# Linear attention reads its state in products of 144 columns, takes its roots ahead of the values, and the second layer's low weight halves are made in the first expert stage

### What is the reference?

```python
# second layer's attention: 16 heads of 8, per batch
q = softplus(l2_normalize(q)); k = softplus(l2_normalize(k))
kv = einsum('bhnd,bhnc->bhdc', k, v) * scale
ksum = sum(k, axis=2) + EPS
norm = 1.0 / einsum('bhnd,bhd->bhn', q, ksum)
out = einsum('bhnd,bhdc,bhn->bhnc', q, kv, norm)

# experts, in both layers (here the second's): one expert counts for each token
h = relu(x @ W1[e] + b1[e]); y = h @ W2[e] + b2[e]; g = silu(gate * y)
```

### Which lines change?

There are three parts. (1) The read of the state is one product of 144 columns (128 of the state and 16 of the sums of k) for each of the four 128-token tiles, where it was one of 128 and one of 16. Its results lie in two banks, the second of which also held nothing but results before; the first holds the state as well. So VectorE's result takes one reciprocal and two multiplications of half the size, follows the reciprocal directly, and stands ahead of the norms; the next state waits for the result and no longer for the reciprocal alone. (2) ScalarE takes the roots of b+1 ahead of the copy of the values of b. (3) The low halves of the second layer's weights, made one per batch in the linear attention, are made one per two steps in the first expert stage: GpSimd casts each weight into a spare buffer, SyncE loads it in float32, VectorE subtracts, SyncE stores the half to memory, and two transfers bring all of them back once the first layer's sum is done. VectorE's loop over the steps of the first expert stage is unrolled.

```diff
--- before.py
+++ after.py
@@ -68,6 +68,8 @@
 
     rows_d = [nc.dram_tensor(f"sorted_rows_{l}", (SLOTS, ROW), F16, kind="Internal").ap() for l in range(2)]
     y_d = [nc.dram_tensor(f"experts_y_{l}", (NT * P, D), F32, kind="Internal").ap() for l in range(2)]
+
+    lo_d = nc.dram_tensor("second_layer_low", (2, E, P, FF), F16, kind="Internal").ap()
 
     with ExitStack() as ctx:
         def sb(name, shape, dt):
@@ -162,6 +164,11 @@
 
         w_in = h16[:, :, :, :, :].rearrange("p a b c n -> p (a b c n)").bitcast(F32).rearrange("p (s n) -> p s n", n=FF)
 
+
+        part_in = tv[:, 0:2 * FF].rearrange("p (s n) -> p s n", s=2)
+        part_hi = tv[:, 2 * FF:4 * FF].bitcast(F16).rearrange("p (s n) -> p s n", s=4)
+        part_lo = sb("part_lo", [P, 4, FF], F16)
+
         scratch = start_f32
 
 
@@ -189,19 +196,21 @@
         BESIDE = 3
         assert 2 * BESIDE + E == NB - 2
 
-        NAMES = ["w_in0", "w_in1", "w_hi", "w_lo",
+        NAMES = ["w_hi",
                  "stats", "norm_step", "newton", "rstd", "xn", "hi", "lo", "xt", "xts", "logits", "lg", "onehot", "routed", "rank",
                  "scat0", "scat1", "scat2", "scat3",
                  "up", "h", "h_hi", "h_hi_v", "h_lo", "down", "y_v"
                  ] + [f"{n}{r}" for n in ("ld", "st") for r in range(RING)]
 
-        ONLY = [["r0", "t_mm", "t_hi", "t_lo", "v_mm", "v_hi", "v_lo", "score", "rmax", "expd", "rcp", "pt", "pt_hi",
+        ONLY = [["w_in0", "w_in1", "w_lo", "r0", "t_mm", "t_hi", "t_lo", "v_mm", "v_hi", "v_lo", "score", "rmax", "expd", "rcp", "pt", "pt_hi",
                  "pt_lo", "pv", "att"],
                 ["silu", "times_att", "added", "under_top", "gate_e"]]
         L = [{n: sem(f"{n}_{l}") for n in NAMES + ONLY[l]} for l in range(2)]
         LIN = {n: sem(f"lin_{n}") for n in ["qk", "v", "sq", "v_one", "norm2", "r0", "newton", "qn", "exp", "sp", "kv", "qt",
                                             "kvs", "qts", "out", "rdn", "att"]}
         Y_IN = [sem(f"y_in{n}") for n in range(len(LOADS))]
+        PART = {n: sem(f"part_{n}") for n in ["in0", "in1", "hi0", "hi1", "hi2", "hi3", "lo", "out0", "out1", "out2",
+                                              "out3", "back"]}
         FIN = {n: sem(f"fin_{n}") for n in ["silu", "times_att", "added"]}
 
         def xnt(l, b):
@@ -309,6 +318,20 @@
                         fill_rows(1)
             load_pieces(0)
 
+            def part_load(n):
+
+                w = (fw1, fw2)[n % 2][n // 2]
+                past(sp_, PART["lo"], n - 1)
+                if n % 2:
+                    dst, src = part_in[:, 1, :].rearrange("p (c d) -> p c d", c=C), w.rearrange("(c p) d -> p c d", p=P)
+                else:
+                    dst, src = part_in[:, 0, :], w
+                sp_.dma_start(dst, src).then_inc(PART[f"in{n % 2}"], 16)
+
+            def part_store(n):
+                sp_.wait_ge(PART["lo"], n + 1)
+                sp_.dma_start(lo_d[n % 2, n // 2], part_lo[:, n % 4, :]).then_inc(PART[f"out{n % 4}"], 16)
+
             def experts(l):
                 def step(s):
 
@@ -326,6 +349,11 @@
                 for s in range(MT):
                     step(s)
 
+                    if l == 0 and s >= 5 and s % 2 and (s - 5) // 2 < 2 * E:
+                        part_load((s - 5) // 2)
+                    if l == 0 and s >= 8 and s % 2 == 0 and (s - 8) // 2 < 2 * E:
+                        part_store((s - 8) // 2)
+
                 for r in range(RING):
                     sp_.wait_ge(L[l][f"st{r}"], 32 * len(range(r, MT, RING)))
 
@@ -340,7 +368,12 @@
             for u in range(NU):
                 load_y(0, u, y_all[u], y_in(0, u)[0])
             load_b2(1)
-            load_pieces(1)
+
+            sp_.wait_ge(L[1]["added"], NU)
+            for w, t in enumerate((w1_16, w2_16[:].rearrange("p e h c d -> p e h (c d)"))):
+                for i in range(4):
+                    sp_.wait_ge(PART[f"out{i}"], 16 * E // 2)
+                sp_.dma_start(t[:, :, 1, :], lo_d[w].rearrange("e p n -> p e n")).then_inc(PART["back"], 16)
             experts(1)
 
             def store(h):
@@ -441,6 +474,16 @@
             def experts(l):
 
                 S = L[l]
+
+                def part_high(n):
+                    past(pool, PART["lo"], n - 3)
+                    w = (fw1, fw2)[n % 2][n // 2]
+                    if n % 2:
+                        dst, src = part_hi[:, n % 4, :].rearrange("p (c d) -> p c d", c=C), w.rearrange("(c p) d -> p c d", p=P)
+                    else:
+                        dst, src = part_hi[:, n % 4, :], w
+                    g.dma_start(dst, src).then_inc(PART[f"hi{n % 4}"], 16)
+
                 for s in range(MT):
                     r = s % RING
                     pool.wait_ge(S[f"ld{r}"], 32 * (s // RING + 1))
@@ -449,6 +492,8 @@
                         g.indirect_dma_start(y_d[l][:, :], bass.IndirectOffsetOnAxis(ids[:, r, t:t + 1], 0),
                                              y_sb[:, s % 4, t, :], None, bounds_check=NT * P - 1,
                                              oob_is_err=False).then_inc(S[f"st{r}"], 16)
+                    if l == 0 and s % 2 == 0 and s // 2 < 2 * E:
+                        part_high(s // 2)
 
             for u in range(NU):
                 pool.wait_ge(s_x[u], 16)
@@ -508,6 +553,8 @@
 
                     act.wait_ge(S["rstd"], j + 1)
                     past(act, S["lo"], u - 1)
+                    if l == 1 and u == 0:
+                        act.wait_ge(PART["lo"], 2 * E)
                     x = unit(x_sb, u)
                     for k in range(KU):
                         n = p * KU + k
@@ -643,10 +690,10 @@
                         counts(1, 2)
                     if within(b - 1, NB):
                         softplus(b - 1, 1 - p)
+                    if within(b + 1, NB):
+                        inv_norm(b + 1)
                     if within(b, NB):
                         values(b, p)
-                    if within(b + 1, NB):
-                        inv_norm(b + 1)
                     if within(b - 2, NB):
                         q_out(b - 2)
                     if isinstance(b, int) and b == 1:
@@ -1069,19 +1116,21 @@
                     v.scalar_tensor_tensor(out=kvs[:, D:D + NH], in0=bank[:, 5, D:D + 1].to_broadcast([P, NH]),
                                            scalar=K_EPS, in1=headcol[:], op0=ALU.add, op1=ALU.mult).then_inc(S["kvs"], 1)
 
-                def inv_sums(b):
+                def result(b):
+                    o = bank[:, 5:8:2, D + NH:(1 + KH) * (D + NH)].rearrange("p a (k n) -> p a k n", k=KH)
                     dve.wait_ge(S["out"], b + 1)
-                    v.reciprocal(rdn[:, :, :].rearrange("p k h -> p (k h)"), bank[:, 5, 2 * D:2 * D + K * NH]
+                    v.reciprocal(rdn[:, :, :].rearrange("p (a k) h -> p a k h", a=2), o[:, :, :, D:D + NH]
                                  ).then_inc(S["rdn"], 1)
-
-                def result(b):
                     dve.wait_ge(S["rdn"], b + 1)
                     if isinstance(b, int) and b == 0:
                         dve.wait_ge(s_zeroed[1], 16)
-                    v.tensor_tensor(att(1, b).rearrange("p k (h d) -> p (k h) d", d=DH),
-                                    bank[:, 7, :].rearrange("p (k d) -> p k d", d=DH),
-                                    rdn[:, :, :].rearrange("p k h -> p (k h)").unsqueeze(2).to_broadcast([P, K * NH, DH]),
-                                    ALU.mult).then_inc(S["att"], 1)
+                    dst = att(1, b)
+                    for i in range(2):
+                        both = slice(KH * i, KH * i + KH)
+                        ins = v.tensor_tensor(dst[:, both, :].rearrange("p k (h d) -> p k h d", d=DH),
+                                              o[:, i, :, 0:D].rearrange("p k (h d) -> p k h d", d=DH),
+                                              rdn[:, both, :].unsqueeze(3).to_broadcast([P, KH, NH, DH]), ALU.mult)
+                    ins.then_inc(S["att"], 1)
 
                 def body(b, j, p):
                     if within(b, NB):
@@ -1089,21 +1138,16 @@
                     if isinstance(b, int) and b == 0:
                         starts()
                     if within(b - 3, NB):
-                        inv_sums(b - 3)
+                        result(b - 3)
                     if within(b + 1, NB):
                         norms(b + 1)
-                    if within(b, NB):
-                        weights_low(1, j, p, p, j + 1)
                     if within(b - 2, NB):
                         state(b - 2)
-                    if within(b - 3, NB):
-                        result(b - 3)
                     if isinstance(b, int) and b in beside:
                         for part in beside[b]:
                             part()
                 begin, hot = choose(1, 1)
                 starts, expert_counts, expert_tiles, tile_marks, tile_experts = routing(1)
-                dve.wait_ge(L[1]["w_hi"], 16 * 2 * E)
```

(38 more changed lines are left out.)

### What does the profiler show before the change?

The page is one execution under the profiler, slowest core; times in us unless marked ns, Lnnn a source line. Parts: engine busy times, 40 slices in busy tenths (PEclk is TensorE's granted clock), DMA queues, the critical chain, the costliest instruction groups (busy, mean ns, idle before and its releaser), DMA issues.

```text
span 669.1 us, 18726 instructions
## 1 busy us (share of the span) xinstructions
PE 504.4 (75%) x5747; PEld 430.7 (64%) x5748; DVE 514.8 (77%) x1134; ACT 481.5 (72%) x1020; POOL 335.9 (50%) x353
## 2 busy tenths in 40 slices
PE   1267999999998999999202474898977999999900
PEld 0255777777777888888101463788876888889800
DVE  4988879899975767677299969889883776767738
ACT  2886888888887767677358875777773776767647
POOL 3600007777733767677400323777770476767720
PEclk9977999999999999999655567999999999999955
DMA  7999000343322434333350370333222244434257
GB/s 258 328 250 242 8 2 25 99 113 111 103 57 46 94 81 91 73 81 74 115 199 1 41 87 18 98 100 94 83 84 47 49 85 82 88 77 88 54 208 296
DMA packets 109950, 69.14 MB, mean 103 GB/s; under 512 B 79194, under 2 KB 93600, under 8 KB 109888
## 3 DMA queue, kind: packets, MB, share of 16 engines
q1 hardware_dynamic: 90048, 47.28, 27.5%
q0 software_dynamic: 19840, 21.07, 13.5%
HBM read 30.93 MB, written 33.18 MB: 96 GB/s over the span
## 4 chain that ended last, share of the span: by engine, by line
PE 49%; DVE 19%; ACT 14%; issue 9%; POOL 4%; DMA 2%; SPq 1%; ACTq 1%; POOLq 0%; DVEq 0%
PE bank L1193 13%; PE bank L1194 13%; PE bank L1195 12%; POOL experts_y L449 4%; PE bank L1310 3%; ACT tv L514 3%; ACT slots L523 3%; PE bank L1375 3%; ACT pt L671 2%; DVE stats L783 2%; PE bank L1361 2%; DVE h L1130 1%; DVE w L1166 1%; DVE x_sb L1173 1%; ACT h L679 1%
## 5 line engine op out<-in xcount | busy, mean ns | idle before, releaser
L449 POOL DMA_INDIRECT experts_y<-prob,ids x156 | 170.8, 1095 | 104.7 <-DVE prob L1136 57.9
L671 ACT ACTIVATE pt<-bank,b 128x256 f32<-128x256 f32 x312 | 122.6, 474 | 61.6 <-PE bank L1195 40.0
L438 POOL DMA_INDIRECT sorted_rows<-xn,pos x128 | 127.3, 995 | 39.4 <-issue 38.4
L1193 PE MATMUL bank<-w,h 128*128 x624 | 121.2, 218 | 6.3 <-DVE h L1130 4.6
L1194 PE MATMUL bank<-w,h 128*128 x624 | 118.6, 218 | 0.1
L1195 PE MATMUL bank<-w,h 128*128 x624 | 118.6, 218 | 0.0
L1193 PE MATMUL bank<-xgt,w 128*128 128x256 f16 x312 | 86.0, 276 | 5.4 <-DVE h L1128 2.9
L1194 PE MATMUL bank<-xgt,w 128*128 128x256 f16 x312 | 85.8, 275 | 0.0
L1195 PE MATMUL bank<-xgt,w 128*128 128x256 f16 x312 | 85.8, 275 | 0.0
L1126 DVE CAST h<-pt 128x512 f16<-128x512 f32 x78 | 35.4, 454 | 50.4 <-ACT pt L671 50.3
L1193 PEld LDWEIGHTS bank<-w,h 128*128 128x128 f16 x624 | 60.3, 97 | 16.5 <-issue 13.3
(11 more groups left out here) (200 smaller groups left out, 1492.1 us busy)
## 6 DMA issues: line engine op xcount, KB each, us to landing
sorted_rows<-slots SPq DMA_DIRECT2D x2, 5031.0 KB, 36.6
w<-experts_y SPq DMA_DIRECT2D x16, 512.0 KB, 7.6
x_sb<-in_L_attn_x SPq DMA_DIRECT2D x8, 512.0 KB, 6.0
h<-in_L_ffn_w SPq DMA_DIRECT2D x16, 256.0 KB
h<-in_L_ffn_W SPq DMA_DIRECT2D x16, 256.0 KB, 3.0
out<-x_sb SPq DMA_DIRECT2D x16, 256.0 KB, 2.9
experts_y<-prob,ids POOLq DMA_INDIRECT x156
w<-in_L_ffn_w POOLq DMA_DIRECT2D x16, 128.0 KB, 27.3
```

The source lines that it names most:

```text
L438: g.indirect_dma_start(rows_d[l][:, :], bass.IndirectOffsetOnAxis(pos[:, t:t + 1], 0), xn16[:, t, :], None).then_inc(L[l][f"scat{t % 4}"], 16)
L449: g.indirect_dma_start(y_d[l][:, :], bass.IndirectOffsetOnAxis(ids[:, r, t:t + 1], 0), y_sb[:, s % 4, t, :], None, bounds_check=NT * P - 1 ...
L671: a.activation(h32[:, g, c * TS:c * TS + TS], bank[:, 2 + 2 * (r % 2) + g, c * TS:c * TS + TS], ACT.Gelu if l == 0 else ACT.Relu, bias=b1[ ...
L1193: pe.matmul(out, left(0), right(0), start=start, stop=False)
```

### What were the times without the change?

| what | value |
|---|---|
| median of 3 runs | 671.11 us (670.56 to 673.94) |
| profiled execution: time, span | 670.88 us, 669.1 us |
| busy over the span | PE 504.4, DVE 514.8, ACT 481.5, POOL 335.9 us |
| 255 to 300 us (first experts) | PE 43.72, DVE 32.52, ACT 32.24, POOL 32.30 us busy of 45 |
| 440 to 470 us (linear attention) | PE 27.25, DVE 26.93, ACT 22.53, POOL 22.99 us busy of 30 |
| first product of layer 1's experts | at 515.48 us |
| last issue of the scatter (L438) | from 499.11 us, 1.37 us |
| mean in the linear attention | low half L752 0.69, clamp of the norms L1046 0.24, result L1081 0.68, roots L613 and L615 0.30 and 0.31 us |

### What was expected?

The prediction took the engines' loop of waits to bound the linear attention and TensorE the first expert stage. It summed +1.5 (experts), -3.7 (start and last read) and +1.5 (steady batches), about -1 us: 670.0 us, range 662 to 676.

### What happened to the run time?

The kernel now needs 1.2% more time.

The changed kernel takes 680.2 us (median of 4, 678.5 to 683.72), against 672.35 for the kernel before beside it: a ratio of 1.0124, 95% interval 1.0073 to 1.0176. Timed again in eight runs it gave 678.91 us against 672.96, ratio 1.0083 (1.0051 to 1.0116). It is slower by about 1%, where 670.0 us and no change were forecast.

A forecast was written before the change was run, and what follows sets the result against it.

The forecast's parts named there:

- no change: Whole kernel: 670.0 us forecast; within 0.5% given chance 0.42, faster by over 0.5% 0.36, slower 0.22.
- one ring contains everything: Linear attention: result precedes norms and roots precede values, so one loop holds everything, 6.14 us against 6.0.
- this sum: Linear attention period: read 1.17, result 1.33, norms 1.50, roots 0.55, values 0.76, products 0.83; sum 6.14 us.
- A gain of 3 us: Start of linear attention: first three batches lose three low halves, -2 us; the two after them perhaps -1.
- 0.7 us was to be won: End of linear attention: the last read of the state is shorter, -0.7 us.
- 16 subtractions of 0.69 us: First expert stage: one every second step on VectorE, nearly fitting its idle 0.68 us per step ahead of the cast.
- charged 1.5 us for all the rest: First expert stage: 0.1 us for each of 16 subtractions for spill and DMA, +1.5 us.
- +1.5 and +1.5 us of loss: +1.5 us in the first expert stage, and about 1.5 us over some twelve steady batches of linear attention.
- 3.7 of gain: Linear attention: -2 us in the first three batches, perhaps -1 in the next two, -0.7 in the last read.
- three estimates on the side of gain: Linear attention: first three batches -2 us, the two after them perhaps -1, shorter last read -0.7.

### Why was the prediction wrong?

**The main cause.** The kernel got about 1% slower because both of its parts cost time where no time was to be won. The linear attention's changes alone made it slower by a factor of 1.0041 (675.11 us against 673.32), the move of the low halves alone by 1.0039 (675.24), and both together by 1.0083 when timed again (678.91 against 672.96). The period of the linear attention, from one state product to the next, went from 6.07 to 6.39 us, although a read of the state became 0.7 us shorter on TensorE and VectorE lost a subtraction of 0.69 us. The move of the halves took the first expert stage from 116.4 to 119.1 us and its drain, from there to the first work on the experts' result y, from 14.9 to 15.9.

**The ring of the linear attention: the right mechanism, too small a size.** The prediction held that in the new order one ring contains everything: read of b-3, reciprocal and result, norms of b+1, roots of b+1, values of b, their products on TensorE, next read. That is what the trace shows: ScalarE waits for the norms 16.0 us in nine periods, a wait that the trace of before has not. With the roots put behind the values again the period fell from 6.39 to 6.14 us, though all 15 periods of that trace took only 0.4 us less together, as the first two and the last were longer there. But the prediction summed 6.14 us and the ring takes 6.4: it has two kinds of turn. In one, reciprocal to norms took 1.39 us, norms to roots 1.50, roots to copy 0.56, copy to products 0.63, the twelve products 0.73 and the read 1.28, together 6.09; in the other the norms to roots took 1.76, copy to products 0.74 and the products 1.02, together with the rest 6.75; two more of the long turns took 6.5. The step that failed is this sum, by 0.25 us a period: 1.39 against 1.33 in the result (where the prediction's own 0.42 us a half and the reciprocal's 0.56 make 1.40), 1.28 against 1.17 in the read, and 1.63 against 1.50 from the norms to the roots, as the mean of the two turns; the other terms nearly cancel. The twelve products were put at 0.83 us, though the one turn read before had 1.02; the mean of the two turns is 0.88.

**The start and the end of the linear attention: gains taken for safe that were not.** A gain of 3 us was forecast for the first five batches, in the first of which VectorE also does the routing. The first state came 0.2 us sooner after the first norms, and the first two periods were 0.44 and 0.63 us shorter: 1.3 us. At the end 0.7 us was to be won by a shorter last read. It was not: the granted clock fell to 0.50 before it, and the last read took 2.26 us and the state ahead of it 1.76, where others took 1.22 and 1.13. The timeline of TensorE in the changed kernel, last two batches:

```profile
514.09 1.22 PE L1438 MATMUL bank<-kvs,pt 128*128 128x144 f32 x8 [0.73 <-DVE kvs L1116]
516.84 1.76 PE L1424 MATMUL bank<-v_one,work 128*128 128x130 f32 x8 [1.53 <-DVE slots L1130]
518.40 1.06 PE L1429 MATMUL bank<-ident,work 128*128 128x128 f32 x4
520.19 2.26 PE L1438 MATMUL bank<-kvs,pt 128*128 128x144 f32 x8 [0.73 <-issue]
524.44 0.39 PE L1256 MATMUL bank<-xgt,w 128*128 128x256 f16 x1 [2.00 <-DVE slots L1130]
```

The 16 us ahead of the last state product, and from it to the first expert product, follow for three kernels: changed, before, and the one with the linear attention of before and only the halves moved. The columns are the stretch, its length, busy time of TensorE's products, its weight loads, VectorE, ScalarE and GpSimd, granted clock of TensorE, DMA share and GB/s.

```profile
500.84:516.84 16.00, 8.93 (x73) 7.73 (x73) 8.21 (x21) 7.27 (x11) 2.39 (x3) 1.00 0.31 62
516.84:524.44 7.60, 4.87 (x20) 4.16 (x21) 2.28 (x6) 1.88 (x2) 0.00 (x0) 0.52 0.03 3
```

```profile
493.31:509.31 16.00, 11.34 (x97) 10.37 (x97) 9.17 (x21) 7.76 (x12) 5.64 (x6) 1.00 0.22 51
509.31:515.48 6.17, 3.50 (x29) 3.20 (x29) 2.81 (x6) 1.88 (x2) 0.00 (x0) 1.00 0.37 64
```

```profile
496.51:512.51 16.00, 11.34 (x97) 10.37 (x97) 8.12 (x19) 7.76 (x12) 4.74 (x5) 1.00 0.27 59
512.51:520.03 7.52, 4.85 (x28) 4.39 (x29) 2.81 (x6) 1.88 (x2) 0.00 (x0) 0.73 0.20 35
```

In the changed kernel TensorE had been busy for 8.93 of the 16 us, where it was busy for 11.34 before, and its wait ahead of each of the last state products is 1.53 us instead of 0.74. From the last state product to the first expert product took 7.6 us instead of 6.2. The Trainium skill (TensorE: Matmul & The Clock Gate, Part 1) says that the throttled clock is the default and that activity releases it. The trace of the changed kernel agrees in that the clock fell after TensorE had been less busy. But that is not the whole of it: with only the halves moved TensorE had been busy for the same 11.34 us as before, and the clock fell all the same, to 0.73 over a distance of 7.5 us. All seven traces of kernels with a part of the change have this fall and the one trace of the kernel before has not, so how much of the 1.4 us is the change's own stays open.

**The state's wait for the result: a cost that was not priced.** The new read puts results into the bank of the state, so the state waits for the whole result and no longer for the reciprocal. The prediction told neither what this costs nor that it closes a second ring. With the roots behind the values that ring, reciprocal, result, state, copy, roots, normalise, took 6.07 us, no less than the old kernel's period, so that the 0.7 us of the read brought nothing there. No run changed the read alone. With the norms moved ahead of the result, VectorE waited 1.3 us for the state each time, the period was 6.68 us and the kernel took 683.68.

**The expert stage: priced by VectorE's idle time, lost beside it.** The prediction fitted 16 subtractions of 0.69 us into the idle time ahead of the cast and charged 1.5 us for all the rest. The subtractions nearly fitted: cut to 8 columns, they left the kernel at 679.1 us, where it took 678.91. But the loss was 3.7 us, 2.7 in the stage and 1.0 in its drain. The term that failed is this charge, 1.5 for 3.7 us.

In the stage each weight now comes in twice and goes out once, which took the DMA share from 0.40 to 0.90. TensorE then waited 2.0 us for loads of its tiles, a wait that it did not have. A second trace of the same kernel took 121.0 us for the stage instead of 119.1, and there VectorE waited 2.9 us for the float32 loads of the halves instead of 0.4. The casts on GpSimd and the unrolled loop of VectorE were not tried apart from the transfers.

The drain's 1.0 us stands ahead of GpSimd's last two issues of rows of y. The first of the two, before and after:

```profile
324.31 0.98 POOL L449 DMA_INDIRECT experts_y<-prob,ids  x1 [0.30 <-issue]
```

```profile
329.30 0.98 POOL L492 DMA_INDIRECT experts_y<-prob,ids  x1 [1.30 <-issue]
```

In both kernels VectorE had made these rows, at 323.02 and at 326.88 us, more than 1 us earlier. From the last issue to VectorE's first work on y it is 7.1 us before and 7.0 after, so the rows did not land more slowly, and from 325 to 330 us the DMA share was 0.01. The idle time is 1.30 to 1.32 us in all six traces with the moved halves, and 0.30 in the two without. What GpSimd does in it the profile does not show, and the cause is open.

**The direction.** The prediction's sum had +1.5 and +1.5 us of loss and 3.7 of gain. Measured in the traces were about +2.9 over all the periods, net of the early gain, +1.4 at the end (perhaps not the change's own), -0.2 at the first state and +3.7 in the experts. It was called "no change" because three estimates on the side of gain had no rows of their own.

### What carries over to other kernels?

Where engines hand a loop around, an instruction that is moved is to be priced by the longest ring of waits that it closes, and not by the load that it takes from the busiest engine: 0.69 us off VectorE in every period won 0.02. Add up every ring that the new order closes, one by one, with the durations of both kinds of turn, and do it again for each wait that became stricter, as where results share a bank with something else. Work moved into a stage bound by TensorE has to fit beside that stage's DMA as well: look at the share, and at whose loads come just in time.

### What did the runs show that was not expected?

The two turns of the same loop differ on TensorE: of the float16 products of 128 columns, twelve took 0.73 us in one turn and 1.02 in the other, at a granted clock of 1.00. The Trainium skill (TensorE: Matmul & The Clock Gate, "Wait — 56ns, not 53.3ns?") gives 55.6 ns from start to start at that width and the full clock; the fast turn agrees with 58 ns between products (459.00 to 459.52 us for nine), the slow turn has 82 (465.46 to 466.20). What makes the slow turn slow was not tried; it is there before the change too, where twelve such products took 1.02 us (447.59 to 448.61 us).

The clamp of the norms, the same instruction each time, took 0.23 us in most periods and 0.39 to 0.48 in four of them; why was not tried.
